# Adapter projections by pairs of samples, main blocks ahead of adapter products, and earlier freed weight buffers

## The diff under test

- `t_gu` works on pairs of samples. Its weights, one tile AX, hold high and low parts side by side: one matmul of 128 output rows multiplies both with the tokens' high part, a second of 64 rows multiplies the high part with the tokens' low part, each over the 256 columns of a pair. The adapter weights A are split in eight pieces rather than two.
- ScalarE then copies the upper 64 rows (`low_t`), VectorE adds them to the lower ones and masks them in one operation for gate and up (`mask_t`); `rhs_gu` and `copy_r` fill RGU.
- Of the adapter weights B the second high copy is made by ScalarE for the first two chunks only; for the others a DMA of GpSimd's queue copies it inside SBUF (`copy_b`).
- TensorE does all main blocks of chunks 0 and 1 before their four adapter products, and both main blocks of chunk 2 before its two.
- The weight buffers are released by the last main matmul of a chunk (`w_free`), not by its last adapter product, and the lists of ScalarE, VectorE and the loads are reordered to match.

The diff, cut to its core (allocations of semaphores and the like are left out):

```diff
--- before.py
+++ after.py
...
-        b_raw = at("b_raw", 122.5, [2 * PAIR, PAIRS, QT])
+        b_raw = at("b_raw", 122.5, [3 * PAIR, PAIRS, QT])
...
         ADN = ring("ADN", 204, 4, [P, 2, HS * RANK], F32R, 0.5)
-        TM = ring("TM", 206, HALVES, [PAIR, 4, QT], F32, 8)
+        TM = ring("TM", 206, HALVES, [2 * PAIR, TOK], F32, 2)
+        TB = ring("TB", 210, HALVES, [2 * PAIR, TOK], F32, 4)
...
         a_raw = at("a_raw", 70.5, [P, B, 2 * KD, RANK])
-        AH = at("AH", 74.5, [P, HALVES, 2 * KD, HS, RANK], F32R)
-        AL = at("AL", 78.5, [P, HALVES, 2 * KD, HS, RANK], F32R)
+        AX = at("AX", 74.5, [P, KD, PAIRS, 2, 2, 2, RANK], F32R)
...
+        def b_first(c):
+            return 2 * PAIR * (c % 2)
+
+        def a_tile(b, which):
+            return AX[:, :, b // 2, which, :, b % 2, :]
+
+        def a_of(b):
+            return a_raw[:, b].rearrange("p (k g) r -> p k g r", g=2)
...
@@ -243,8 +253,9 @@
             def load_b(c):
                 if c >= 2:
                     sp.wait_ge(b_lo, c - 1)
...
-                    row = PAIR * (c % 2) + RANK * (b % 2)
+                    row = b_first(c) + RANK * (b % 2)
...
@@ -272,11 +283,11 @@
             load_wd(1)
             load_w(3)
             load_b(3)
-            load_wd(2)
             load_b(4)
             load_w(4)
+            load_wd(2)
+            sp.wait_ge(r_lo, 4)
             sp.wait_ge(r_copy, 2)
-            sp.wait_ge(r_lo, 2)
...
 
+            def copy_b(c):
+                pool.wait_ge(b_hi, c + 1)
+                r, other = b_first(c), 2 * PAIR - b_first(c)
+                pool.dma_start(BGU[c % 2][other:other + PAIR], BGU[c % 2][r:r + PAIR]).then_inc(b_copy[c % 2], 16)
+
+            for c in range(2, FC):
+                copy_b(c)
...
-                high(AH[:, h].rearrange("p k b r -> p b k r"), a_raw[:, h * HS:(h + 1) * HS]).then_inc(a_hi, 1)
+                for b in range(h * HS, h * HS + HS):
+                    high(a_tile(b, 0), a_of(b)).then_inc(a_hi, 1)
...
                 if c >= 2:
-                    act.wait_ge(gate_done[1], c - 1)
+                    act.wait_ge(w_free, c - 1)
...
                     act.wait_ge(gate_done[1], c - 1)
-                rows = b_raw[PAIR * (c % 2):PAIR * (c % 2) + PAIR]
-                high(BGU[c % 2][PAIR:2 * PAIR], rows)
-                high(BGU[c % 2][0:PAIR], rows).then_inc(b_hi, 1)
+                r = b_first(c)
+                high(BGU[c % 2][r:r + PAIR], b_raw[r:r + PAIR]).then_inc(b_hi, 1)
+                if c < 2:
+                    other = 2 * PAIR - r
+                    high(BGU[c % 2][other:other + PAIR], b_raw[r:r + PAIR]).then_inc(b_twice, 1)
+
+            def low_t(h):
+                act.wait_ge(t_done, h + 1)
+                high(TB[h][:, :], TGU[h][2 * PAIR:4 * PAIR, :]).then_inc(t_low, 1)
 
             def rhs_gu(h):
-                act.wait_ge(t_masked, 4 * h + 4)
-                high(RGU[0:PAIR, h], TM[h][:, :, :]).then_inc(r_hi, 1)
-                high(RGU[2 * PAIR:3 * PAIR, h], TM[h][:, :, :]).then_inc(r_copy, 1)
+                act.wait_ge(t_masked, h + 1)
+                for g in range(2):
+                    r = slice(g * PAIR, g * PAIR + PAIR)
+                    high(RGU[r, h, 2 * g:2 * g + 2], TM[h][r, :]).then_inc(r_hi, 1)
+
+            def copy_r(h):
+                for g in range(2):
+                    r, other = g * PAIR, PAIR - g * PAIR
+                    last = high(RGU[other:other + PAIR, h, 2 * g:2 * g + 2], TM[h][r:r + PAIR, :])
+                last.then_inc(r_copy, 1)
...
@@ -447,28 +480,32 @@
             split_x(6)
             split_x(7)
             split_a(1)
+            low_t(0)
             split_b(0)
             rhs_gu(0)
+            low_t(1)
             split_b(1)
             rhs_gu(1)
+            split_w(2)
+            copy_r(0)
+            copy_r(1)
+            split_t(T1)
             silu(0, 0)
+            silu(0, 1)
+            split_b(2)
             silu(1, 0)
-            split_t(T1)
-            silu(0, 1)
-            split_w(2)
+            silu(1, 1)
             split_t(T2)
+            split_w(3)
+            split_s(3)
+            split_b(3)
             split_t(T3)
-            split_t(T4)
-            split_b(2)
             split_act0(0)
             split_wd(0)
-            silu(1, 1)
-            split_w(3)
             split_act0(1)
             split_wd(1)
+            split_t(T4)
             silu(2, 0)
-            split_s(3)
...
-                dve.wait_ge(a_hi, h + 1)
-                rest(AL[:, h].rearrange("p k b r -> p b k r"), a_raw[:, h * HS:(h + 1) * HS],
-                     AH[:, h].rearrange("p k b r -> p b k r")).then_inc(a_lo, 1)
+                for b in range(h * HS, h * HS + HS):
+                    dve.wait_ge(a_hi, b + 1)
+                    rest(a_tile(b, 1), a_of(b), a_tile(b, 0)).then_inc(a_lo, 1)
...
-                r = PAIR * (c % 2)
-                rest(BGU[c % 2][2 * PAIR:3 * PAIR], b_raw[r:r + PAIR], BGU[c % 2][r:r + PAIR]).then_inc(b_lo, 1)
+                r = b_first(c)
+                rest(BGU[c % 2][PAIR:2 * PAIR], b_raw[r:r + PAIR], BGU[c % 2][r:r + PAIR]).then_inc(b_lo, 1)
 
             def mask_t(h):
-                dve.wait_ge(t_done, h + 1)
-                for q in range(4):
-                    p, r = q % 2, slice(q * PAIR, q * PAIR + PAIR)
-                    nc.vector.tensor_tensor(TM[h][:, q, :].rearrange("p (b n) -> p b n", b=2),
-                                            TGU[h][r, p * QT:(p + 1) * QT].rearrange("p (b n) -> p b n", b=2),
-                                            pair_mask[r, 2 * p:2 * p + 2].unsqueeze(2).to_broadcast([PAIR, 2, P]), ALU.mult).then_inc(t_masked, 1)
+                dve.wait_ge(t_low, h + 1)
+                nc.vector.tensor_tensor(TB[h][:, :], TGU[h][0:2 * PAIR, :], TB[h][:, :], ALU.add).then_inc(t_sum, 1)
+                dve.wait_ge(t_sum, h + 1)
+                nc.vector.tensor_tensor(TM[h][:, :].rearrange("p (u b n) -> p u b n", u=2, b=2), TB[h][:, :].rearrange("p (u b n) -> p u b n", u=2, b=2),
+                                        pair_mask[0:2 * PAIR].rearrange("p (u b) -> p u b", u=2).unsqueeze(3).to_broadcast([2 * PAIR, 2, 2, P]),
+                                        ALU.mult).then_inc(t_masked, 1)
 
             def rhs_gu(h):
-                dve.wait_ge(t_masked, 4 * h + 4)
-                dve.wait_ge(r_hi, h + 1)
-                rest(RGU[PAIR:2 * PAIR, h], TM[h][:, :, :], RGU[0:PAIR, h]).then_inc(r_lo, 1)
+                dve.wait_ge(t_masked, h + 1)
+                for g in range(2):
+                    r = slice(g * PAIR, g * PAIR + PAIR)
+                    dve.wait_ge(r_hi, 2 * h + g + 1)
+                    rest(RGU[2 * PAIR:3 * PAIR, h, 2 * g:2 * g + 2], TM[h][r, :].rearrange("p (u n) -> p u n", u=2), RGU[r, h, 2 * g:2 * g + 2]).then_inc(r_lo, 1)
...
@@ -722,28 +761,28 @@
             mask_t(1)
             split_b(1)
             rhs_gu(1)
+            split_w(2)
+            sum_t(T2)
+            sum_t(T3)
             act_plain(0, 0)
+            act_plain(0, 1)
+            split_t(T1)
+            split_b(2)
             act_plain(1, 0)
-            sum_t(T2)
-            split_t(T1)
-            act_plain(0, 1)
-            split_w(2)
-            sum_t(T3)
+            act_plain(1, 1)
             sum_t(T4)
+            sum_w(3)
+            split_w(3)
             split_t(T2)
+            split_s(3)
+            split_b(3)
             split_t(T3)
-            split_t(T4)
-            split_b(2)
             split_act0(0)
             split_wd(0)
-            act_plain(1, 1)
-            sum_w(3)
-            split_w(3)
+            split_t(T4)
             split_act0(1)
             split_wd(1)
             act_plain(2, 0)
-            split_s(3)
-            split_b(3)
 
...
             def t_gu(h):
-                pe.wait_ge(a_lo, h + 1)
+                pe.wait_ge(a_lo, HS * (h + 1))
                 pe.wait_ge(x_lo, (h + 1) * KD)
-                for k in range(KD):
-                    cols = [t[:, h, 2 * k:2 * k + 2].rearrange("p g b r -> p (g b r)") for t in (AH, AL)]
-                    last = product(TGU[h][:, :], cols[0], cols[1], PH[:, k, half(h)], PL[:, k, half(h)], k == 0, k == KD - 1)
+                for p in range(2):
+                    cols, toks = slice(p * QT, (p + 1) * QT), slice(h * TOK + p * QT, h * TOK + (p + 1) * QT)
+                    for k in range(KD):
+                        both = AX[:, k, 2 * h + p].rearrange("p l g s r -> p (l g s r)")
+                        nc.tensor.matmul(TGU[h][:, cols], both, PH[:, k, toks], start=(k == 0), stop=(k == KD - 1), skip_group_check=True)
+                        last = nc.tensor.matmul(TGU[h][0:2 * PAIR, cols], both[:, 0:2 * PAIR], PL[:, k, toks], start=False, stop=(k == KD - 1), skip_group_check=True)
                 last.then_inc(t_done, 1)
...
-                        product(bank[:, :], wh, wl, PH[:, k, half(h)], PL[:, k, half(h)], k == 0)
```

(35 more changed lines are left out.)

## What the kernel has to compute

```python
gate = x @ W_gate.T + 0.5 * (x @ A_gate[id].T) @ B_gate[id].T   # F = 1376
up   = x @ W_up.T   + 0.5 * (x @ A_up[id].T)   @ B_up[id].T
act  = silu(gate) * up
down = act @ W_down.T + 0.5 * (act @ A_down[id].T) @ B_down[id].T
x = x + down @ dequantize(q_w, scales).T + bias
x = x + ffn_adapters(cond_adapters(x, lang_id))                 # top-2 of 8 routed adapters each
```

## The kernel as it stood

| quantity | value |
|---|---|
| median of 3 runs | 312.16 us (311.95 to 312.32) |
| the profiled execution, its own time | 312.08 us |
| the profiled execution, span | 310.3 us |
| granted TensorE clock over the span | 1.00 |
| TensorE matmul (PE) busy | 304.4 us, 98% |
| VectorE (DVE) busy | 191.3 us, 62% |
| ScalarE (ACT) busy | 147.8 us, 48% |
| from 40 to 50 us: PE, DVE, ACT busy | 8.72, 9.87, 9.01 us |
| waits of TensorE named by the profile | 1.3 us for the first memset, 1.3 us for BGU's low part |
| silu, ScalarE, mean of one | 595 ns |

### Profiler output for the unedited kernel

One profiled execution on the slowest core, in us unless ns is written; L12 is line 12 of the kernel. 1 busy time (PEld: TensorE's weight loads), 2 busy tenths in 40 slices (PEclk: granted clock), 3 DMA queues, 4 the chain that ended last, 5 costly groups with the idle time before them and its releaser, 6 DMA issues.

```text
span 310.3 us, 4084 instructions
## 1 busy us (share of the span) xinstructions
PE 304.4 (98%) x1370; PEld 246.9 (80%) x1370; DVE 191.3 (62%) x379; ACT 147.8 (48%) x245; POOL 4.9 (2%) x13
## 2 busy tenths in 40 slices
PE   8999989999999999999999999999999999999995
PEld 6888868888888888888888878888877868778784
DVE  1588998646658575865656667935546464453444
ACT  4568696716476756666554545722234330400100
POOL 2400000000000000000000000000000000000000
PEclk9999999999999999999999999999999999999999
DMA  6825413422120303121024623114000000000303
GB/s 190 277 55 174 139 42 121 112 75 76 44 101 18 104 16 110 27 86 35 0 80 172 241 117 91 48 25 180 0 0 3 0 0 0 2 0 0 135 2 135
DMA packets 13142, 23.54 MB, mean 76 GB/s; under 512 B 2850, under 2 KB 6306, under 8 KB 12738
## 3 DMA queue, kind: packets, MB, share of 16 engines
q1 hardware_dynamic: 12722, 22.13, 21.6%
q0 software_dynamic: 400, 1.16, 1.3%
HBM read 21.18 MB, written 2.10 MB: 75 GB/s over the span
## 4 chain that ended last, share of the span: by engine, by line
PE 91%; DVE 5%; ACT 2%; issue 1%; POOL 0%; DVEq 0%; ACTq 0%; POOLq 0%
PE bank L920 26%; PE bank L921 25%; PE bank L922 25%; PE bank L937 3%; PE bank L1017 2%; PE bank L984 2%; PE bank L983 2%; DVE TXL L590 1%; ACT RGU L322 1%; PE bank L1150 1%; PE bank L1151 1%; DVE XF L913 1%; DVE TF L653 1%; ACT BGU L322 1%; PE bank L1029 1%
## 5 line engine op out<-in xcount | busy, mean ns | idle before, releaser
L920 PE MATMUL bank<-PH,WSH 128*128 128x512 f32 x88 | 34.6, 393 | 0.0
L921 PE MATMUL bank<-PL,WSH 128*128 128x512 f32 x88 | 34.5, 392 | 0.0
L922 PE MATMUL bank<-PH,WSL 128*128 128x512 f32 x88 | 34.3, 389 | 0.0
L920 PE MATMUL bank<-PH,LH 128*128 128x512 f32 x80 | 31.6, 395 | 0.0
L922 PE MATMUL bank<-PH,LL 128*128 128x512 f32 x80 | 31.2, 389 | 0.0
L921 PE MATMUL bank<-PL,LH 128*128 128x512 f32 x80 | 31.1, 389 | 0.0
L920 PE MATMUL bank<-TXH,WSH 128*128 128x512 f32 x64 | 25.0, 391 | 0.0
L921 PE MATMUL bank<-TXL,WSH 128*128 128x512 f32 x64 | 25.0, 391 | 0.0
L922 PE MATMUL bank<-TXH,WSL 128*128 128x512 f32 x64 | 24.9, 389 | 0.0
L322 ACT ACTIVATE BGU<-b_raw 32x1024 fp32r<-32x1024 f32 x22 | 23.4, 1062 | 1.6 <-DMA b_raw<-in_b_gu 1.2
L590 DVE TENSOR_TENSOR BGU<-b_raw,BGU 32x1024 fp32r<-32x1024 f32 x11 | 13.4, 1217 | 10.4 <-ACT BGU L322 10.2
(11 more groups left out here) (172 smaller groups left out, 652.3 us busy)
## 6 DMA issues: line engine op xcount, KB each, us to landing
wd_raw<-in_w_dn SPq DMA_DIRECT2D x22, 256.0 KB, 2.7
w_raw<-in_w_gu SPq DMA_DIRECT2D x9, 512.0 KB, 3.4
l_raw<-in_l_w SPq DMA_DIRECT2D x2, 1536.0 KB, 6.3
out_t<-XF SPq DMA_DIRECT2D x8, 256.0 KB, 2.1
b_raw<-in_b_gu SPq DMA_DIRECT2D x88, 16.0 KB, 1.6
XF<-in_x SPq DMA_DIRECT2D x4, 256.0 KB, 5.2
XF<-in_x POOLq DMA_DIRECT2D x4, 256.0 KB, 4.8
q_sc<-in_q_scale SPq DMA_DIRECT2D x1, 1024.0 KB, 4.8
```

What stands on the lines that cost most here:

```text
L920: nc.tensor.matmul(bank, wh, mh, start=start, stop=False, skip_group_check=True)
L921: nc.tensor.matmul(bank, wh, ml, start=False, stop=False, skip_group_check=True)
L922: return nc.tensor.matmul(bank, wl, mh, start=False, stop=stop, skip_group_check=True)
```

## Timing with the edit

Change in run time: -0.73%.

| kernel | median | runs | ratio to the kernel before (95% interval) |
|---|---|---|---|
| before, timed beside it | 312.00 us | 6 (311.80 to 312.32) | |
| changed | 309.69 us | 6 (309.25 to 310.64) | 0.9927 (0.9912 to 0.9942) |

The change makes the kernel 2.3 us faster. The profiled execution of the changed kernel took 309.69 us, with a span of 307.9 us where the one before had 310.3; the granted clock is 0.999 over it, the full level of 2.4 GHz as before.

What follows compares the result with a forecast made beforehand. TensorE, busy for 98% of the span at full clock, was taken to set the end. Sum: 312.2 - 1.6 (projection) - 1.3 (stall) + 0.3 (new waits) = 309.6 us, range 308.8 to 311.0.

Steps and rivals of the forecast that it cites:

- The projection was to save 1.6 us: Adapter projection on TensorE: 24 matmuls of 512 columns (5.44 us) become 32 of 256 at 0.12 us (3.84 us).
- The wait of 1.28 us: TensorE's stall before 43.28 us, for VectorE's low part of chunk 2's adapter weights; 1.3 us expected back.
- The reason given for that: VectorE's split stands behind one of four difference splits, and chunk 2's adapter product comes after both its main blocks.
- A new wait of 0.2 us: Chunk 2's first main block needs the bank that the first silu and product free; estimated 0.2 us added.
- Another 0.1 us: Second half's projection starts earlier while its weights' low part comes in four pieces; 0.1 us added.
- The copy of B by a DMA: ScalarE's second copy of the adapter weights becomes a DMA, expected to land well before it is read; no time counted.
- The strongest way to the slower side: VectorE, nearly always busy up to 53 us, falls behind; chunk 3 waits some 4 us: 313.6 us; chance of slower 0.07.

## Afterwards

### Why the prediction was right

The main cause of the gain of 2.3 us is twofold. The adapter projection, which works on pairs of samples, takes 3.74 us of TensorE instead of 5.44; with it put back and all else kept, the kernel took 311.46 us rather than 309.69. And new lists of ScalarE and VectorE close the one wait of TensorE in this stage, for the low part of chunk 2's adapter weights, which had cost 1.54 us: VectorE starts that low part at 36.61 us instead of 42.01. With these lists TensorE may even ask for chunk 2's adapter weights 5.4 us earlier than the change does, and does not wait (309.88 us). Two new waits, one for a freed bank ahead of chunk 2 and one for ScalarE in chunk 3, take 0.30 and 0.47 us back.

The forecast was 309.6 us, from 308.8 to 311.0, and faster; 309.69 us was measured. The gain itself was forecast as 2.6 us and came out as 2.3; the time agrees better than the gain because the kernel before, too, took 312.00 us this time and not the 312.2 from which the sum starts. Point by point:

- The projection was to save 1.6 us if its weight loads keep the pace of 0.12 us: right. The 32 matmuls of 256 columns start 0.117 us apart, and 1.70 us are saved. The Trainium skill, "TensorE: Matmul & The Clock Gate", Back-to-back issue gap, gives 262 cycles at 2.4 GHz for an isolated matmul of 256 columns and 518 for one of 512, an estimate of 109 and 216 ns. The trace has 117 and 228 ns, close to these; the 131 ns that the same section gives as sustained for 512 columns are not reached in these fp32 products.
- The wait of 1.28 us was to go, with 1.3 us back: right, and a little small. Counted by the starts of the matmuls and with the slow restart behind it, the wait had cost 1.54 us.
- The reason given for that had two halves, that the split of chunk 2's adapter weights comes earlier in VectorE's list and that TensorE asks later. The first alone is enough (309.88 us with TensorE's request put back). The second alone, in the kernel before, gains nothing (312.85 us, where the kernel before took 312.27 beside it): ScalarE's list kept chunk 2's silu ahead of chunk 3's weight sums and moved the wait there.
- A new wait of 0.2 us was forecast for the bank that the first silu and product free: right, 0.30 us. Another 0.1 us was forecast for the A weights in four pieces: there was none; they are ready 0.2 us before they are read.
- The copy of B by a DMA was to land well before it is read: right. Chunk 2's is issued at 35.84 us, the nine copies of the kernel take 2.2 us in the median and 3.6 at most, and the product reads it at 45.99. The forecast gave this part no gain, and that was an omission: with all copies left to ScalarE the kernel took 310.84 us, 1.15 us more, because ScalarE's copy from bank to bank in chunk 3 (the seed, which TensorE waits for) came later by one copy of the weights. The Trainium skill, "DMA: Bandwidth & Descriptors", Anatomy of one DMA, gives a fixed 2.0 us and 436 GB/s, an estimate of 2.3 us for 128 KB; the trace agrees with its median of 2.2 us (2.1 to 3.6).
- What was missing: a wait of 0.47 us in chunk 3 for that seed. The split of the last token sum had been put ahead of chunk 2's silus on ScalarE; with that split behind the seed the wait was gone (4.11 us for the stretch instead of 4.57), and the kernel took 309.13 us; from the projection to the end it was 0.3 us shorter than the changed kernel.
- The strongest way to the slower side, that VectorE falls behind and chunk 3 waits for its splits some 4 us, did not happen. It was ScalarE's list, not VectorE's, that was late in chunk 3, by 0.3 us.

So the sum was right within 0.1 us by luck in part, because small errors cancel. Besides the lower start of 312.00 us these are, by the traces: the closed wait and the projection brought 0.34 us more than forecast, the wait for the seed and the bank took 0.57 us more, and the A weights 0.1 us less. One hidden assumption would have failed: that the saving of the projection holds by itself. With the projection by pairs alone, in the old order, the kernel took 313.55 us, slower than before (312.28 beside it). There TensorE waited 2.9 us more, 2.5 of them for ScalarE's copies of the projection's result and 0.4 for VectorE's low part of chunk 2's main weights, and kept the old wait.

What stays open: how much of the earlier splits comes from releasing the weight buffers by the main blocks, and how much from the order of the lists. The two were not tried apart, and the lists say why that is not simple. In the old list ScalarE's split of chunk 2's main weights stands behind the second silu of chunk 0, which waits for the same adapter product as the old release does; the earlier release alone would not move that split. In the new list the split stands ahead of copies that this adapter product needs, so with the old release each would wait for the other without end: the new order of this split needs the earlier release. This is read from the code and not measured. The kernel with the projection by pairs alone had one particular order of ScalarE's pieces; another might lose less.

### What to carry to other kernels

An engine that is busy for 98% of the span still gains from a shorter piece only if the engines that feed it are ready that much sooner: the same 1.7 us of matmuls were worth 1.7 us in one order and came with a loss of 1.3 us in the other. When work in one engine's list is moved, look up each other list for the entry that waits for it, and move that entry too; one adapter product moved alone (312.85 us against 312.27) only moved the wait. When a list is reordered, ask of each entry what is the first thing behind it that the bottleneck engine reads: one split of 1.04 us ahead of two silus cost 0.47 us.

### What the runs showed of the hardware

- A wait costs TensorE more than the idle time that the trace shows. Where it waits for ScalarE in chunk 3 of the changed kernel, 0.16 us of idle time are recorded, but the work behind it runs 0.47 us late: the first matmul starts 0.32 us after its turn, the next follows after 0.34 instead of 0.23 us. The first difference lies in the records: the matmul ahead has a record of 0.39 us where its turn takes 0.23, so 0.16 us of any wait are hidden under it. Longer waits show the same (1.28 us recorded and 1.44 by the starts in the kernel before, 1.27 and 1.43 with all copies of B left to ScalarE). The slow second matmul also stands behind the wait of 0.30 us at 34.99, for which the trace names no idle time at all.
- A part of the scatter of the runs can arise before the change acts. With the split of the last token sum moved behind the seed, the profiled execution of 309.99 us reached the projection at 18.80 us (the changed kernel at 18.19) after two waits for the first tokens' low part, and the other three executions of that kernel took 308.97 to 309.24 us. Whether the changed kernel's own scatter (309.25 to 310.64 us) comes from there is not shown.
